# A decoder layer with routed experts: tokens sorted by pair of experts instead of by expert, and one more shared part ahead of the expert stage

### What does this kernel compute?

```python
flat = layernorm(x).reshape(S, C)                      # S = 2048, C = 256
shared = swiglu(flat @ w_in.T) @ w_out.T               # hidden 512
g_probs = softmax(flat @ wg.T + gb)                    # 2 groups
g_idx = argmax(g_probs)
e_probs = softmax(where(group(e) == g_idx, flat @ we.T + eb, -inf))
topv, topi = top_k(e_probs * g_prob, 2)                # two experts of the chosen group
h = swiglu(flat @ w1.T)
routed = sum over e of (h * w_se[:, e:e+1]) @ w2[e].T  # w_se: topv at topi, else 0
x = x + shared + routed
```

### Which lines change?

The sort key is the pair of experts: 12 pairs (6 in each group) instead of 8 experts. A token has one slot instead of two, so there are 16 scatters and 16 gathers; there are at most 27 tiles instead of 39. Each tile is multiplied by two matrices, into the two halves of a 512-wide row of `ys`. VectorE finds each token's pair (`expert_pairs`, per round of tiles), the slot arithmetic is over 12 columns instead of 8, and GpSimd writes a table of pair codes. The S units and shared product of group 0 run ahead of the expert stage, and the signal of the shared product is given per half. Gathers start with 12 row buffers of 512 instead of 12 of 256, and the order of the routed adds and shared adds behind the expert stage changes with it.

```diff
-NT = (CHOICES * B * S + NE * (P - 1)) // P
+PAIR_SETS = [(g * PER_GROUP + a, g * PER_GROUP + b)
+             for g in range(GROUPS) for a in range(PER_GROUP) for b in range(a + 1, PER_GROUP)]
+NC = len(PAIR_SETS)
+NT = (B * S + NC * (P - 1)) // P
...
-        ys = nc.dram_tensor("ys", [SLOTS, D], F32, kind="Internal").ap()
+        ys = nc.dram_tensor("ys", [SLOTS, CHOICES * D], F32, kind="Internal").ap()
...
-            BEHIND = UNITS.index("S00")
+            BEHIND = UNITS.index("S10")
...
-                    for c in range(CHOICES):
-                        d = nc.gpsimd.indirect_dma_start(
-                            hs[:, :], bass.IndirectOffsetOnAxis(ap=slot[:, c, T:T + 1], axis=0), h_slot(T), None,
-                            bounds_check=SLOTS - 1, oob_is_err=False)
-                        d.then_inc(scattered, 16)
+                    nc.gpsimd.indirect_dma_start(
+                        hs[:, :], bass.IndirectOffsetOnAxis(ap=slot[:, T:T + 1], axis=0), h_slot(T), None,
+                        bounds_check=SLOTS - 1, oob_is_err=False).then_inc(scattered, 16)
...
-                for n in range(B * CHOICES):
+                for n, T in enumerate(OUT_ORDER):
                     if n >= YGS:
-                        pool.wait_ge(added, n - YGS + 1)
-                    T, c = OUT_ORDER[n // CHOICES], n % CHOICES
+                        pool.wait_ge(added, CHOICES * (n - YGS + 1))
...
+                def expert_pairs(r):
...
+                    link(nc.vector.tensor_scalar(unsel[:, tiles, :], sel[:, tiles, :], -BIG, BIG, ALU.mult, ALU.add))
+                    link(nc.vector.tensor_tensor(wse[:, tiles, :], wse[:, tiles, :], sel[:, tiles, :], ALU.mult))
+                    linked()
+                    link(nc.vector.tensor_tensor(low_, ids, unsel[:, tiles, :], ALU.add))
+                    link(nc.vector.tensor_tensor(high_, ids, unsel[:, tiles, :], ALU.subtract))
+                    linked()
+                    link(nc.vector.tensor_reduce(chosen_id[:, 0, tiles], low_, AX.X, ALU.min))
+                    link(nc.vector.tensor_reduce(chosen_id[:, 1, tiles], high_, AX.X, ALU.max))
+                    linked()
+                    link(nc.vector.scalar_tensor_tensor(code[:, tiles], chosen_id[:, 0, tiles], float(NE),
+                                                        chosen_id[:, 1, tiles], ALU.mult, ALU.add))
+                    linked()
+                    nc.vector.tensor_tensor(pairs[:, tiles, :], wide(code[:, tiles], NC),
+                                            codes[:].unsqueeze(1).broadcast_to([P, n, NC]),
+                                            ALU.is_equal).then_inc(pairs_done, 1)
...
                 for m in range(HT):
                     unit(f"S3{m}")
+                unit("S00")
                 shared_out(3)
+                for m in range(1, HT):
+                    unit(f"S0{m}")
+                shared_out(0)
...
-                    for k in range(HT):
-                        mm = product(Y_BANKS[i % BUFS], (hT(0, i)[:, k, :], hT(1, i)[:, k, :]),
-                                     tuple(w[:, k, bass.ds(offset, D)] for w in w2s), k == 0, k == HT - 1)
+                    for c in range(CHOICES):
+                        for k in range(HT):
+                            mm = product(Y_BANKS[i % BUFS][:, c * D:(c + 1) * D], (hT(0, i)[:, k, :], hT(1, i)[:, k, :]),
+                                         tuple(w[:, k, bass.ds(offset[c], D)] for w in w2s), c == 0 and k == 0, k == HT - 1,
+                                         skip_group_check=True)
```

More of the change, by code:

```diff
@@ L56 @@
 HSLOTS = 12
+N_TABLE = 3 * NC + 1
 def build(nc, x, ctxT, wq, wk, wv, wr, xq, xk, xv, xr, w1, win, wout, w2, wgate, bgate, out):
@@ L112, in build @@
         shared_mm, shared_added = sem("shared_mm"), sem("shared_added")
+        pair_step, pairs_done = sem("pair_step"), sem("pairs_done")
         slots_zero, sel_done, slot_mm, slot_step, slots_known, experts_known, weights_known = (
@@ L116, in build @@
         scattered = sem("scattered")
-        w2_copied, w2_hi, w2_lo, unsel_done = sem("w2_copied"), sem("w2_hi"), sem("w2_lo"), sem("unsel_done")
+        w2_copied, w2_hi, w2_lo = sem("w2_copied"), sem("w2_hi"), sem("w2_lo")
         w2_in = [sem(f"w2_in{k}") for k in range(HT)]
@@ L300, in build @@
         logits = sb("logits", [P, B, NG])
-        earlier = sb("earlier", [P, NE, NE])
+        earlier = sb("earlier", [P, NC, NC])
         before = sb("before", [P, P], F32R)
@@ L305, in build @@
         slot_ids = sb("slot_ids", [1, NT])
+        expert_ids = sb("expert_ids", [P, NE])
+        codes = sb("codes", [P, NC])
+        next_expert = sb("next_expert", [1, CHOICES, NC])
         def k_rows(w):
@@ L477, in _ @@
                     step(2 * NGRP - 1, j, 2)
+                    if j == LN_AT:
+                        nc.gpsimd.iota(expert_ids[:], pattern=[[1, NE]], base=0, channel_multiplier=0,
+                                       allow_small_or_imprecise_dtypes=True).then_inc(ffn_consts, 1)
+                        for n, pair in enumerate(PAIR_SETS):
+                            nc.gpsimd.memset(codes[:, n:n + 1], float(pair[0] * NE + pair[1])).then_inc(ffn_consts, 1)
+                            for c in range(CHOICES):
+                                nc.gpsimd.memset(next_expert[:, c, n:n + 1],
+                                                 float(PAIR_SETS[min(n + 1, NC - 1)][c] - pair[c])).then_inc(ffn_consts, 1)
                     if j == LN_AT + 1:
@@ L921, in build @@
             wse = fb("wse", [P, B, NE])
-            sel = fb("sel", [P, B, NE], F32R)
+            sel = fb("sel", [P, B, NE])
             unsel = fb("unsel", [P, B, NE])
[L924 to L929, removed]
+            chosen_id = fb("chosen_id", [P, CHOICES, B])
@@ L930, in build @@
+            code = fb("code", [P, B])
+            pairs = fb("pairs", [P, B, NC], F32R)
+            tiles_of = fb("tiles_of", [P, NC])
+            base = fb("base", [P, NC])
+            ends = fb("ends", [P, NC])
+            slot_of = fb("slot_of", [P, B])
+            slot = fb("slot", [P, B], mybir.dt.int32)
             weight = fb("weight", [P, CHOICES, B])
-            expert_of = fb("expert_of", [1, NT])
-            offsets = fb("offsets", [1, NT], mybir.dt.int32)
+            expert_of = fb("expert_of", [1, CHOICES, NT])
@@ L940, in build @@
-            passed = logitsT[0:1, 0:NT * NE].rearrange("p (i e) -> p i e", e=NE)
+            low, high = scratch(above, 0), scratch(above, 1)
+            match1, match2 = scratch(mask, 0), scratch(above, 3)
+            full = above[:, 0:NC * B].rearrange("p (e t) -> p e t", t=B)
+            before_e = above[:, NC * B:NC * B + NC * NC].rearrange("p (a b) -> p a b", a=NC)
+            pos, own = (ties[:, n * NC * B:(n + 1) * NC * B].rearrange("p (t e) -> p t e", e=NC) for n in range(2))
+            passed = logitsT[0:1, 0:NT * NC].rearrange("p (i e) -> p i e", e=NC)
@@ L942, in build @@
+            steps_to = [t[0:1, 0:NT * NC].rearrange("p (i e) -> p i e", e=NC) for t in (above, ties)]
             H_ORDER = [g * TPG + t for g in ORDER for t in range(TPG)]
             S_ORDER = (3, 0, 1, 2)
-            AHEAD = B - 2
+            AHEAD = B
             OUT_ORDER = [g * TPG + t for g in S_ORDER for t in range(TPG)]
@@ L954, in h_slot @@
                 return (above, ties)[n - HSLOTS - 2][:]
-            slots_ps = psW[:, 0, 0:(B + 1) * NE].rearrange("p (t e) -> p t e", e=NE)
+            slots_ps = psW[:, 0, 0:(B + 1) * NC].rearrange("p (t e) -> p t e", e=NC)
             ABS = [psS, psT]
             T_BANKS = [psS[:, 0, :], psS[:, 1, :], psW[:, 0, :]]
-            Y_BANKS = [psT[:, 0, 0:D], psT[:, 1, 0:D], psW[:, 1, 0:D]]
+            Y_BANKS = [psT[:, 0, :], psT[:, 1, :], psW[:, 1, :]]
             def hT(n, i):
@@ L969, in y_rows @@
             def y_rows(i):
-                return z[:, i % BUFS, :]
+                return (flat(z[:, 0:2, :]), flat(z[:, 2:4, :]), above[:])[i % BUFS]
             def yg(n):
-                return chunk(LOADS + n % YGS // 2)[:, (n % 2) * D:(n % 2 + 1) * D]
+                return chunk(n % YGS)
             GSTEPS = 19
+            PSTEPS = 7
             N0 = PIECES.index("wout")
@@ L994, in _ @@
                     sp.dma_start(w2s[1][:, k, :].bitcast(F32), w2_raw[k]).then_inc(w2_in[k], 16)
-                sp.wait_ge(scattered, B * CHOICES * 16)
+                sp.wait_ge(scattered, B * 16)
                 def load_slots(i):
@@ L1011, in _ @@
                     if T // TPG == S_ORDER[-1]:
-                        sp.wait_ge(shared_added, 2 * NGRP)
+                        sp.wait_ge(shared_added, 2 * (NGRP - 1) + T % TPG // 2 + 1)
                     sp.wait_ge(added, CHOICES * (i + 1))
@@ L1023, in _ @@
                     pool.wait_ge(h_done, u + 1)
[L1024 to L1028 removed]
+                    nc.gpsimd.indirect_dma_start(
```

(106 more changed lines are left out.)

13 lines of the change are left out of this document (4 added, 9 removed).

### Where does the old version spend its time?

The page is one execution under the profiler, slowest core; times in us unless marked ns, Lnnn a source line. Parts: engine busy times, 40 slices in busy tenths (PEclk is TensorE's granted clock), DMA queues, the critical chain, the costliest instruction groups (busy, mean ns, idle before and its releaser), DMA issues. The chain is left out here.

```text
span 832.7 us, 16943 instructions
## 1 busy us (share of the span) xinstructions
PE 792.1 (95%) x5859; PEld 670.7 (81%) x5859; DVE 418.6 (50%) x1265; ACT 453.9 (55%) x1475; POOL 281.2 (34%) x302
## 2 busy tenths in 40 slices
PE   7999999999999999999999999999899579999796
PEld 6788888888888887888888888887677469998686
DVE  4556455455645645544443543457477234332347
ACT  3766556565656766665665556667454125453221
POOL 1444224233422645442352253243006710000743
PEclk9999999999999999999999999999999879999989
DMA  6797000000000201000000002000133535663423
GB/s 191 265 391 255 1 1 0 0 0 0 0 0 2 75 26 52 1 27 1 0 0 25 0 0 101 0 28 1 38 166 139 202 139 170 199 198 101 120 83 102
DMA packets 33607, 64.53 MB, mean 77 GB/s; under 512 B 3412, under 2 KB 15060, under 8 KB 32980
## 3 DMA queue, kind: packets, MB, share of 16 engines
q1 hardware_dynamic: 29460, 51.27, 18.6%
q0 software_dynamic: 4096, 12.59, 4.5%
HBM read 38.02 MB, written 30.02 MB: 82 GB/s over the span
## 5 line engine op out<-in xcount | busy, mean ns | idle before, releaser
L438 POOL TENSOR_TENSOR prob<-prob,rsum 128x512 f32<-128x512 f32 x128 | 133.3, 1042 | 356.7 <-DVE rsum L650 356.7
L531 ACT ACTIVATE prob<-psS,nmin 128x128 f32<-128x128 f32 x512 | 181.2, 368 | 50.8 <-PE psT L782 42.3
L629 DVE CUSTOM_DVE_ANT_0 psS<-psS,mask 128x128 f32<-128x128 f32 x256 | 66.4, 322 | 79.3 <-PE psS L771 79.3
L531 ACT ACTIVATION_READ_ACCUMULATOR prob<-psS,nmin 128x1 f32 x512 | 105.2, 206 | 0.0
L632 DVE TENSOR_REDUCE nmin<-psS 128x4 f32<-128x512 f32 x64 | 43.9, 686 | 82.7 <-PE psS L771 82.5
L782 PE MATMUL psT<-ident,prob 128*128 128x128 f32 x512 | 81.1, 281 | 2.7 <-DVE oT_lo L612 2.7
L142 PE MATMUL psA<-wo_lo,oT_hi 128*128 128x256 f32 x256 | 77.7, 303 | 0.0
L771 PE MATMUL psS<-kt,q 64*128 64x128 f32 x1024 | 74.8, 286 | 1.9 <-ACT prob L531 1.9
L1036 POOL DMA_INDIRECT stage<-ys,slot x32 | 34.1, 1065 | 121.6 <-DMA ys<-z 97.7
L782 PEld LDWEIGHTS psT<-ident,prob 128*128 128x128 f32 x512 | 58.9, 141 | 19.9 <-issue 3.7
L509 ACT ACTIVATE v<-psW 128x512 f32<-128x512 f32 x64 | 38.3, 598 | 66.8 <-PE psW L144 66.8
(11 more groups left out here) (284 smaller groups left out, 1951.7 us busy)
## 6 DMA issues: line engine op xcount, KB each, us to landing
hs<-above SPq DMA_DIRECT2D x1, 9984.0 KB, 30.7
stage<-hs SPq DMA_DIRECT2D x39, 256.0 KB, 2.8
ys<-z SPq DMA_DIRECT2D x39, 128.0 KB, 1.8
w_lo<-w_raw SPq DMA_DIRECT2D x4, 1024.0 KB, 7.9
stage<-ctxT SPq DMA_DIRECT2D x4, 512.0 KB, 4.2
out<-xres SPq DMA_DIRECT2D x16, 128.0 KB
xres<-x SPq DMA_DIRECT2D x3, 512.0 KB, 8.3
stage<-wq SPq DMA_DIRECT2D x2, 512.0 KB, 5.8
```

The costliest lines, as they stand in the source:

```text
L438: nc.gpsimd.tensor_tensor(prob[:, r, :], prob[:, r, :], rsum[:, r].unsqueeze(2).broadcast_to([P, TPG, P]), ALU.mult).then_inc(prob_done, 1)
L531: e = nc.scalar.activation(prob[:, n, :], flat(psS[:])[:, n * P:(n + 1) * P], ACT.Exp, bias=nmin[:, n:n + 1], scale=-1.0, accum_out=psums[ ...
L629: m = nc.vector.tensor_tensor_reduce(sc, sc, mask[:], 1.0, LARGE, ALU.add, ALU.min, nmin[:, i * TPG + n:i * TPG + n + 1])
```

### How long did it take before?

| | |
|---|---|
| median of 3 runs | 829.43 us (825.66 to 830.3) |
| the profiled execution: its own time, its span | 834.55 us, 832.7 us |
| mean granted TensorE clock | 0.978 |
| PE busy | 792.1 us, 95% |
| DVE / ACT / POOL busy | 418.6 / 453.9 / 281.2 us |
| scatter to `hs`, issued by GpSimd | 32 times 256 KB, from 627.8 to 669.9 us |
| gather from `ys`, issued by GpSimd | 32 times 128 KB, from 768.6 to 825.6 us |
| DMA traffic | 64.53 MB |

### Faster or slower?

New time over old: 1.0049, so close to no change.

The changed kernel took 832.91 us (median of 21 executions, 829.35 to 835.39) against 829.25 us for the kernel before (median of 21, 824.45 to 831.14). The ratio is 1.0049, with a 95% interval of 1.0034 to 1.0063: slower by half a per cent, 3.7 us.

The account below looks back on a forecast made before the run. It took TensorE to set the pace in the feed-forward's second half, except during the 32 scatters and at the end. Terms 13 + 1 + 3 - 22 = -5 us, and a little more for the clock, gave 823 us, range 811 to 837.

Parts of the forecast that it names:

- a little for the clock: Whole kernel: beyond the sum of -5 us, a little more gained where the clock stays up, giving 823 us.
- Expert stage, +13 us: Expert tiles: 27 tiles of 3.4 us take about 91 us, with 648 matmuls where 468 stood; grows by 13 us.
- Front, +1 us: Last H unit to first expert: 38 us before; now 34 us of matmuls plus 5 us of stalls, +1 us.
- The rival in which the late starts stay with the change: Front: ScalarE's late starts are not from scatters and stay; front grows 15 us, total near 838 us; no separate chance given.
- Gate, +3 us: VectorE's longer pair and slot chain adds 3 us.
- Tail, -22 us: Last expert to end: 67 us falls to 45 us; 17 us of matmuls leave, 16 gathers end well before the matmuls.

### Why was the prediction wrong?

The main cause of the outcome: the pair sort trades scatters for matmuls, one for one. With the pair sort alone, group 0 left behind the experts, the kernel took 829.43 us against 828.64 us (ratio 0.9998, 0.9973 to 1.0023): the front, which is the stretch from the first S unit to the first transpose of the expert stage, fell from 34.4 to 16.7 us and the tail, from TensorE's first matmul behind the experts to the end, by 3.9 us, while the expert stage grew by 18.5 us and the stage ahead of the front, with the gate and the H units, by 3.1. Group 0 ahead on top of that added 16.9 us to the front and took only 14.0 us out of the tail. That is the loss: 832.91 us against 829.25 us for the kernel before, +3.7 us.

The gain is the scatters' own: scattering each token's first choice alone, in the kernel before, shortened the front from 34.4 to 16.9 us, and the kernel from 828.64 to 813.5 us (the rows of the second choice stay zero there). The price is the matmuls' own: two matrices for each of 27 tiles are 54 products where 39 were made, and with every tile's offsets fixed the expert stage took 90.4 us with 54 products and 69.1 us with 39: 21.3 us for 180 matmuls, 0.118 us each. The 12 tiles that went gave some of it back, and the stage of the whole change grew by 18.3 us.

I forecast 823 us, 6 us faster, as 13 + 1 + 3 - 22 = -5 and a little for the clock. Term by term:

- **Expert stage, +13 us: the step that failed most.** The mechanism, more matmuls on the engine that sets the pace, was right; the term measured +18.3 us. I put the tile at 0.48 + 2.9 = 3.4 us, 27 of them at 91 us, and the stage before at 78 us by eye. Counted as I did, from the first product to the end of the stage, it measured 95.8 us against 77.4: the base was near, and the new tile was 3.55 us in the mean instead of 3.4, which over 27 tiles is 4 of the 5 us. What I left out is that TensorE reads each tile's offsets itself, now two a tile: with fixed offsets the tile took 3.29 us, and the whole stage 7.5 us less. The kernel before has 39 such reads. A tile with one product and a fixed offset took 1.87 us, the mean tile of the kernel before 1.98 us, so that its reads cost 39 times 0.12, an estimate of 4.6 us. So the reads explain about 3 us of the growth of 18.3.
- **Front, +1 us: near, in part by luck.** It measured -0.8 us; counted as I had, from the last H unit to the first product of an expert, it went from 38.5 to 35.5 us, -3 us. I had allowed 5 us of stalls beside 34 us of matmuls, and there was no stall: 33.6 us, with TensorE busy for 20 of 20 us. The mechanism was right in that the scatters cause the late starts: with 16 in the kernel before they all but went. The rival in which the late starts stay with the change did not happen. Group 0 filled little of the idle time by itself: in the kernel before, with 32 scatters, it lengthened the front by 12.5 for its 17 us.
- **Gate, +3 us: near.** The stage of the gate and the H units measured +2.1 us in the table. Counted as I had, to the end of the last H unit, it is +4.2 us (49.9 to 54.1 us): the table's stage before also holds 1.9 us in which TensorE already stood because of the scatters.
- **Tail, -22 us: too much by 4 us.** It measured -17.8 us. I reckoned 17 us for the matmuls that left and 5 us for gathers that end before the matmuls do. The move of group 0 brought 14.0 us, the shorter run of gathers 3.9 us. From TensorE's last matmul to the end it was 4.7 us instead of 6.5, as I had it; but 16 gathers of 256 KB took from 785 to 806 us and fell on the first shared product, and TensorE's own part of the tail lost 16 us for 17 us of matmuls. With 8 gathers (two tiles of tokens add the rows of one, so half the rows are left out) the tail was 40.5 us, 8.3 us less.

So the directions of the two large terms were right, and both were off by 4 to 5 us in the same direction, on a sum of only 5 us. The lesson in the arithmetic is that the forecast was the small difference of an 18 us loss and an 18 us gain, and 50% for "faster" was too sure.

The prediction had the place of the delay wrong. It says that the scatters hold ScalarE back; ScalarE waits for TensorE's signal, and that is what comes late. In the kernel before:

```profile
656.05 0.63 PE L144 MATMUL psS<-w_hi,wq_lo 128*128 128x512 f32 x1
...
666.32 0.69 DVE L1229 TENSOR_TENSOR silu<-psS,silu 128x512 f32<-128x512 f32 x1 [8.46 <-issue]
667.06 0.79 PE L142 MATMUL psS<-w_hi,wq_hi 128*128 128x512 f32 x1 [6.14 <-DVE silu L1229]
```

The matmul at 656.05 us is the last of a unit and ends at 656.7 us. The trace's event of the semaphore on which ScalarE waits for it stands at 665.66 us, 9.0 us later, and the SiLU starts at 665.69 us. The signals of the other engines came at once at that time: VectorE starts 0.04 us behind that SiLU, TensorE 0.05 us behind VectorE. The SiLUs before and behind it started 6.2 and 13.2 us after their matmuls' end; During the gathers VectorE, too, got the event of a shared product that ended at 792.4 us 1.95 us late. As the ends of matmuls are modelled in the profile, it is not shown whether the results or only the signals came late.

A part of the front's loss is the clock. In the kernel before TensorE stood for 1.9, 6.1 and 3.9 us, and the granted clock was at half (the level of 1.2 GHz) from 653.4 to 656.8, from 663.7 to 670.5 and from 673.9 to 680.7 us. From its first to its last matmul a unit took 2.6 us at the full clock and 3.8, 4.2 and 4.9 us where it ran partly or wholly in these stretches: an estimate of 5 us of the 17.5. With 16 scatters the clock stayed at 1.00 there.

What stays open: how the indirect DMAs make TensorE's signals late; the runs changed their number, and with it both their traffic and GpSimd's issuing. In the 24 us in which ScalarE of the kernel before was latest, the view of the DMA queues has these lines:

```profile
## 3 DMA queue, kind: packets, MB, share of 16 engines
q0 software_dynamic: 1360, 4.46, 48.6%
q1 hardware_dynamic: 204, 0.39, 5.5%
```

They are from 651 to 675 us, and there is no line of the instruction queue: no block of instructions was fetched in that time, so the lateness is not such a fetch taking long. The Trainium skill, "Runtime: NRT & Kernel Launch", section "Instruction fetch mechanics", has each engine fetch its code in blocks of 16 KiB through a DMA queue of its own, at a cost that is mostly hidden; by that rule too the fetch is no suspect here, and the trace agrees: its packets of this kind hold 16 KB on one queue and 8 KB on another, and none starts between 641.3 and 687.5 us. Whether the 4 us of the pair chain can be had back by ordering VectorE otherwise was not tried.

### What carries over to other kernels?

When a change removes idle time and adds work to the engine that bounds the kernel, try the two apart: here half of the change (fewer scatters) was worth 15 us and its price (15 more products) 21 us. Count the bounding engine's instructions before anything else, as the forecast did with 468 and 648 matmuls, but take the time of a tile as the mean over the stage and not from one tile: 0.15 us a tile was 4 us here. Here idle time caused by a burst of indirect DMAs was removed by a shorter burst, and hardly by more work placed beside it. And look at what an idle engine waits for before you call it late: the idle time in brackets is not a delay.

### What did the runs show of the hardware?

- While indirect DMAs were issued back to back, one each 1.3 us, the signals of TensorE to ScalarE and VectorE came late, and TensorE's matmuls came with gaps, though the data of neither depends on them. In the kernel before the SiLU was on time until 14 us after the first scatter, 1.6 us behind its matmuls some 18 us after it, then 3.7, 6.2, 9.0 and 13.2 us. With 16 gathers it was 4.9 us behind, 16 us after the first; with 8 gathers, over in 11 us, it was never late. Sixteen scatters, of which the last three had gaps of 1.6 us between them, did no harm in the changed kernel; in its variant with fixed offsets and 39 products one SiLU was 2.0 us behind.
- Reading a matmul's column offset from memory on TensorE, and using it, costs time even where the values were known long before: 97.9 us against 90.4 us for 27 tiles with two reads each, 0.28 us a tile. Where tiles with one and two products alternate it was 85.4 against 69.1 us, 0.60 us a tile. One such load took 0.30 us in the changed kernel (median of 54) and 0.35 us in the kernel before (median of 39).
- With nothing in the way, 180 matmuls of 128x128 by 128x256 took 21.3 us, 0.118 us each, although the profile shows each as 0.28 us long; the distance of their starts is what counts.
